# Scatter of a result issued in front of the gather of later rows, in the FFN stage of a routed two-layer kernel

### What is the reference?

```python
y = cond(x, cond_64)                                   # first routed layer, (4, 1024, 512)
logits = jnp.einsum('bsd,ed->bse', y, Wg)
topw, sel = jax.lax.top_k(logits, 2)
topw = jax.nn.softmax(topw, axis=-1)
cw = jnp.sum(jax.nn.one_hot(sel, 8) * topw[..., None], axis=-2)
z = jnp.einsum('bsd,eod->bseo', y, We) + be
out = x + jnp.einsum('bseo,bse->bso', z, cw)
```

### Which lines change?

POOL's loop over the 78 slots issues the scatter of slot `g` first and the gather of slot `g + 4` second. Waits, buffers and the other engines stay as they are.

```diff
             for g in range(2 * NF):
                 if g + ROWS_RING == NF:
                     pool.wait_ge(routed[2], 1)
                     pool.wait_ge(o_stored, 16 * HALF)
+                scatter_z(g)
                 if g + ROWS_RING < 2 * NF:
                     gather_ffn(g + ROWS_RING)
-                scatter_z(g)
```

### What did one profiled run look like?

The page is one execution under the profiler, slowest core; times in us unless marked ns, Lnnn a source line. Parts: engine busy times, 40 slices in busy tenths (PEclk is TensorE's granted clock), DMA queues, the critical chain, the costliest instruction groups (busy, mean ns, idle before and its releaser), DMA issues.

```text
span 1073.1 us, 17783 instructions
## 1 busy us (share of the span) xinstructions
PE 998.7 (93%) x4720; PEld 767.7 (72%) x4721; DVE 616.8 (57%) x1017; ACT 310.5 (29%) x588; POOL 329.6 (31%) x378
## 2 busy tenths in 40 slices
PE   7999999799999999999999999999799999998940
PEld 6788888566666666666578888888677887776830
DVE  5767644655555555555465545766565644555637
ACT  4412225333333333333422223333211111111100
POOL 0000023332333333000055421113355565555610
PEclk9999999899999999999999999999999999999975
DMA  9711256889787877533478873544554466888689
GB/s 326 255 48 40 79 196 214 271 267 279 238 256 234 246 243 243 169 117 111 143 244 267 260 230 103 158 133 132 201 167 145 150 196 227 294 305 298 208 315 380
DMA packets 143559, 225.10 MB, mean 210 GB/s; under 512 B 14856, under 2 KB 75784, under 8 KB 143384
## 3 DMA queue, kind: packets, MB, share of 16 engines
q1 hardware_dynamic: 112496, 123.77, 34.4%
q0 software_dynamic: 28944, 97.01, 28.4%
q10 hardware_dynamic: 2072, 3.71, 1.1%
HBM read 145.79 MB, written 78.64 MB: 209 GB/s over the span
## 4 chain that ended last, share of the span: by engine, by line
PE 79%; DMA 11%; DVE 4%; issue 2%; POOL 1%; ACT 1%; DVEq 0%; SPq 0%; ACTq 0%; POOLq 0%
PE ps_gu L1046 34%; PE ps_o L1046 16%; PE ps_o L1143 11%; DMA z_rows<-res,z_index 5%; PE ps_hT L961 2%; DMA last_z<-z_rows 2%; PE ps_o L1094 2%; PE ps_gu L961 2%; PE ps_yT L961 2%; PE ps_xT L961 1%; DMA slot_rows<-y_rows,idx 1%; PE ps_o L993 1%; PE ps_r L1183 1%; PE ps_r L1021 1%; PE ps_yT L1183 1%
## 5 line engine op out<-in xcount | busy, mean ns | idle before, releaser
L1046 PE MATMUL ps_o<-ffn_w,rows_T 128*128 x936 | 239.0, 405 | 7.8 <-DVE rows_T L1841 4.5
L1046 PE MATMUL ps_gu<-gu_w,rows_T 128*128 x852 | 240.5, 431 | 1.8 <-DVE rows_T L1841 1.3
L1046 PEld LDWEIGHTS ps_gu<-gu_w,rows_T 128*128 128x128 f32 x852 | 162.4, 191 | 68.1 <-issue 35.1
L1046 PEld LDWEIGHTS ps_o<-ffn_w,rows_T 128*128 128x128 f32 x936 | 171.7, 190 | 46.5 <-issue 10.8
L845 POOL DMA_INDIRECT gather_ring<-in_x,idx x71 | 72.3, 1018 | 289.2 <-DMA x_slots<-gather_ring 175.8
L1143 PE MATMUL ps_o<-down_w,hid_T 128*128 x284 | 133.8, 594 | 1.1 <-ACT hid_T L1358 0.6
L1841 DVE TENSOR_TENSOR rows_T<-ps_xT,rows_T 128x512 fp32r<-128x512 f32 x126 | 86.7, 688 | 71.1 <-ACT rows_T L1358 71.1
L2026 DVE TENSOR_TENSOR res<-ps_o,bias 128x512 f32<-128x512 f32 x78 | 53.9, 691 | 104.8 <-PE ps_o L1046 57.9
L1358 ACT ACTIVATE rows_T<-ps_xT 128x512 fp32r<-128x512 f32 x126 | 75.8, 602 | 115.3 <-PE ps_xT L961 109.2
L942 POOL DMA_INDIRECT z_rows<-res,z_index x78 | 77.4, 992 | 101.7 <-DVE res L2026 91.7
L1046 PE MATMUL ps_gu<-sh_w,rows_T 128*128 128x512 f32 x384 | 100.2, 408 | 1.2 <-ACT rows_T L1358 0.7
(11 more groups left out here) (197 smaller groups left out, 1255.4 us busy)
## 6 DMA issues: line engine op xcount, KB each, us to landing
rows<-x_slots SPq DMA_DIRECT2D x284, 64.0 KB
cond_slots<-res SPq DMA_DIRECT2D x71, 256.0 KB
x_slots<-gather_ring POOLq DMA_DIRECT2D x35, 512.0 KB, 5.5
we_raw<-in_L_ffn_We SPq DMA_DIRECT2D x32, 256.0 KB, 4.1
fin_z<-z_rows SPq DMA_DIRECT2D x16, 512.0 KB, 6.4
last_z<-z_rows SPq DMA_DIRECT2D x16, 512.0 KB, 7.0
x_in<-in_x SPq DMA_DIRECT2D x7, 1024.0 KB, 8.1
gu_raw<-in_L_cond_w_gate SPq DMA_DIRECT2D x8, 512.0 KB, 3.9
```

Of the source, the lines that this page charges most:

```text
L1046: ins = pe.matmul(dst, lhs(l, c), rhs(r, c), start=n == 0, stop=n == len(steps) - 1)
```

### What were the times without the change?

| what | before |
|---|---|
| time, median of 3 runs (lowest to highest) | 1072.61 us (1068.24 to 1075.55) |
| profiled execution: its time, its span | 1074.81 us, 1073.1 us |
| busy: PE, DVE, POOL | 998.7 us (93%), 616.8 us (57%), 329.6 us (31%) |
| matmuls of the FFN slots, `ps_o<-ffn_w,rows_T` | x936, 239.0 us |
| gathers `slot_rows<-y_rows,idx` on POOL | x78, 1020 ns each, median 3.9 us to landing |
| scatters `z_rows<-res,z_index` on POOL | x78, 992 ns each, median 3.9 us to landing |
| chain that ended last: PE, DMA, DVE | 79%, 11%, 4% of the span |

### What happened to the run time?

Change in run time: +2.7%.

The changed kernel takes 1099.47 us (median of 4 runs, 1098.61 to 1102.91) against 1071.71 us (4 runs, 1068.24 to 1075.55): ratio 1.0266, 95% interval 1.0236 to 1.0295. It is slower by 27.8 us; the forecast was 1088 us, 1075 to 1103.

The account below looks back on a forecast made before the run. The FFN stage was taken as bound by PE in its quiet parts, 3.23 us a slot, with DMA busy 0.88 in the loaded stretch. 5 us (quiet slots and tail) plus 10 us (loaded stretch) gave +15 us: 1088 us, range 1075 to 1103.

Parts of the forecast that it names:

- the quiet parts: FFN stage stretches without the first half's loads and stores, bound by PE at 3.23 us a slot; 5 us with the tail.
- the tail: End of the FFN slots, where the last stores and loads of `x` still run; shares the forecast's 5 us.
- the loaded stretch: 25 FFN slots while the first half's results are loaded and stored, DMA busy 0.88, 3.6 us a slot; forecast +10 us.
- no scatter moves and every gather goes one slot later: POOL's stream: alternation stays, the gather behind scatter g becomes slot g+4's, no longer g+5's; lead 7.2 to 4.0 us.
- the new lead of 4.0 us just suffices in the quiet parts: FFN gathers land in 3.8 us there, so only slots whose result DVE's routing work holds back miss; 5 us with the tail.
- lateness in the loaded stretch is 25 / 4 x 1.6 = 10 us: Gathers beside loads and stores land in 5.6 us, the median 1.6 us late; 10 us, all on PE's path.
- once per ring of four slots: Loaded stretch: a gather's lateness was to return every four slots, hence 25 / 4 times 1.6 us.
- the new misses might hide in old waits: Loaded stretch: later gathers hide in 9 us already lost to late scatters and gathers; 1074 us, within 1% given chance 0.28.

### Why was the prediction right, and the terms that missed?

Main cause: each gather of a slot's rows went out one slot later, so its lead, the time from its issue to the turn (PE's transpose, which is the first to read the rows), fell from about 7.2 us to about 4.0 us, against a landing of 3.8 us in the median; the reserve fell from about 3.4 us to about 0.2 us. The kernel lost 27.8 us (1071.71 to 1099.47 us), and PE's wait for gathered rows rose from 6.2 us in 5 places to 22.8 us in 20.

The traces carry this further. At those places the turn starts 0.04 to 0.05 us after its rows have landed, and the first matmul of the product behind it comes a median of 1.05 us after the start of the turn in the changed kernel, where it is 0.36 us for most turns that need not wait. Against a pace of 3.23 us from product to product, the changed kernel lost 32.1 us at these 20 turns and the kernel before 8.8 us at its 5: 23.3 us of the 27.2 us that arise between slots 1 and 77. The number of turns held up in this way falls as the lead grows, in all the kernels that were run with one lead throughout:

| change | lead by the schedule | turns held up, of 78 |
|---|---|---|
| scatter first, each gather one more slot later | 0.8 us | 49 |
| scatter first (the change) | 4.0 us | 20 |
| scatter first, each turn four matmuls later | 5.0 us | 15 |
| gather first, but made to wait for the same result | 5.3 us | 10 |
| gather first (the kernel before) | 7.2 us | 5 |
| gather first, each turn four matmuls later | 8.2 us | 0 |

The first of these kernels took 1260.19 us. What was not run is the scatter first with a fifth buffer of rows, which would give the gathers their old lead in the new order.

The forecast put 5 us on the quiet parts and the tail and 10 us on the loaded stretch; 15.5 and 11.7 us were measured.

- **That no scatter moves and every gather goes one slot later** held. POOL's stream alternated between the two before and after, with a gather 1.29 us behind each scatter near 900 us in both; only the slot number of the gather changed. A gather made to wait for the same result but issued in front of the scatter was slow as well (1085.97 us against 1069.56 us), so a place behind the scatter alone does not explain the loss.
- **That the new lead of 4.0 us just suffices in the quiet parts, with 5 us put on them and the tail together**, is the step that failed, and nearly the whole of the miss. They cost 6.3 us beside the routing work, 5.2 us in the quiet slots after it and 4.0 us in the tail, 15.5 us. The lead was about as computed (3.9 us for slots 29, 33, 42 and 46), but the median landing of 3.8 us was the wrong thing to hold against it: between 860 and 900 us single gathers took up to 4.5 us, and each one that is late stops PE. And 4.0 us is the lead behind an on-time result. The prediction named the slots where DVE's routing work holds a result back, but put too little on them: the gather that follows the result inherits its delay. The chain of waits of the changed kernel shows it (start us, us, what):

```profile
773.85 3.46 DMA slot_rows<-y_rows,idx
...
777.35 0.67 PE ps_xT L961 x4
778.05 0.61 ACT rows_T L1358
778.68 0.69 DVE rows_T L1841
779.37 0.21 DVE r_a L1748
...
782.38 0.26 DVE r_scores L1767 x2
...
783.48 0.70 DVE res L2026
...
784.45 0.99 POOL z_rows L942
...
785.74 3.86 DMA slot_rows<-y_rows,idx
...
789.64 0.67 PE ps_gu L961 x4
...
795.60 0.99 POOL z_rows L942
...
796.89 3.78 DMA slot_rows<-y_rows,idx
```

  The scatters at 784.45 and 795.60 are of slots 5 and 8, three apart, since a slot is turned ahead of multiplying the slot before it. The chain here runs from the landing through the turn and the split of the rows into their high and low parts to 3.3 us of routing work on DVE (`r_a` to `r_scores`), and only then to the bias of slot 5, whose product had ended at 781.43; then come the scatter and the next gather of the loop. One round takes 11.9 and 11.2 us for three slots, where PE needs 3 x 3.23 = 9.7 us. Before, the bias of slot 5 came late as well (785.16 us), but the gather of slot 10 that went out behind its scatter at 787.43 still landed 2.1 us ahead of its turn.
- **That lateness in the loaded stretch is 25 / 4 x 1.6 = 10 us** came out near, 11.7 us over 24 slots, but not by its parts, so its size was luck. The gathers landed faster than the 5.6 us of the kernel before: in the changed kernel, for 900 to 1010 us, the median was 4.2 us, with DMA busy 0.77 of the time instead of 0.88 (900 to 990 us before). What stopped PE were the late ones: those that held up a turn there took 4.84 to 7.55 us. Nor did lateness return once per ring of four slots: the loop through scatter and gather spans three slots, and the turns held up in this stretch were those of slots 43, 48, 50, 52, 56, 58, 60 and 64, eight where 25 / 4 makes six.
- **That the new misses might hide in old waits** happened in part: DVE's wait for scatters to land fell from 39.7 us to 10.8 us. No gain shows for it: the gathers' DMA took the scatters' place on the chain that ended last, 5% of the span.

The Trainium skill (DMA: Bandwidth & Descriptors, section "Anatomy of one DMA — SWDGE (gpsimd) path", the path of DMAs that POOL issues) fits a DMA's time as 2.0 us plus bytes / 436e3. An estimate from that page for a gather of 128 rows of 2 KB is 2.0 + 0.6 = 2.6 us. In the changed trace the gathers issued between 766 and 860 us took a median of 3.4 us from the start of the issue to landing, 0.8 us more than the estimate, and the measurement decides; without the 0.97 us of the issue on POOL 2.4 us are left. Beside the loads they run to 7.6 us.

### What carries over to other kernels?

Swapping two issues in a loop in which they alternate anyway changes no order, only which iteration's transfer goes out: count the slots of lead. A prefetch that stands behind a wait for the result of the current work inherits every slip of that result; its lead has to cover these slips and the late landings, not the median landing. Find the loop that closes through the prefetch, and divide its length by the slots it really spans.

### What did the runs show of the hardware?

With the gathers two slots later than before, PE's granted clock fell too. These are the matmuls of the FFN slots in that kernel over the whole run, and its stretch 860 to 1040 us (us, busy us of each engine, granted clock, DMA share, GB/s):

```profile
L1047 PE MATMUL ps_o<-ffn_w,rows_T 128*128 x936 | 278.8, 454 | 15.3 <-issue 11.3 <-ACT rows_T L1359 3.3 <-DVE res L2027 0.4
```

```profile
860.00:1040.00 180.00, 133.52 (x521) 99.42 (x520) 56.29 (x91) 18.52 (x31) 62.71 (x64) 0.86 0.40 128
```

The same 936 matmuls took 278.8 us against 239.0 us, at a granted clock of 0.86 where the kernel before had 1.00 between 860 and 990 us: part of that stretch ran at the lower of the two levels, 1.2 GHz, in a kernel whose PE waited 120.9 us for gathered rows, in 50 places. So some 40 us of what this execution lost (1246.01 us against 1074.81 us in the profiled execution before, 171 us) are slower matmuls. In the changed kernel the same matmuls took 239.8 us, so the clock has next to no part in its loss.
